# Finishing the merged node rows by fifths, and starting the neighbour sums beside the last store

**Profiler page.** One profiled execution on the slowest core, in us unless ns is written; L12 is line 12 of the kernel. 1 busy time (PEld: TensorE's weight loads), 2 busy tenths in 40 slices (PEclk: granted clock), 3 DMA queues, 4 the chain that ended last, 5 costly groups with the idle time before them and its releaser, 6 DMA issues. The chain is left out here.

```text
span 4087.8 us, 76312 instructions
## 1 busy us (share of the span) xinstructions
PE 3300.5 (81%) x24219; PEld 2212.1 (54%) x24219; DVE 2805.8 (69%) x6824; ACT 1702.7 (42%) x3682; POOL 2877.9 (70%) x2229
## 2 busy tenths in 40 slices
PE   0499999999999999995259877777777778557886
PEld 0246666666666666674236555554555555346663
DVE  3558888888888888876628755555555566478872
ACT  3254444444444444422124433333333332156651
POOL 4488888887777777423778888888888883568860
PEclk9899999999999999977579988888888887589897
DMA  2233333333333333322124433333333332112220
GB/s 58 50 65 87 81 88 86 87 86 85 88 85 84 82 87 85 71 63 74 43 50 87 83 70 72 68 68 68 67 69 72 68 69 44 36 34 44 43 48 28
DMA packets 612701, 277.99 MB, mean 68 GB/s; under 512 B 450601, under 2 KB 572877, under 8 KB 611716
## 3 DMA queue, kind: packets, MB, share of 16 engines
q1 hardware_dynamic: 263920, 103.06, 11.5%
q0 software_dynamic: 110784, 80.17, 11.2%
q10 hardware_dynamic: 237600, 89.88, 9.0%
HBM read 164.01 MB, written 106.40 MB: 66 GB/s over the span
## 5 line engine op out<-in xcount | busy, mean ns | idle before, releaser
L900 PE MATMUL L_e_ps_z<-L_e_xT,L_w_abs 128*128 128x500 f32 x2700 | 1499.9, 642 | 0.0
L825 POOL DMA_INDIRECT L_e_xs<-in_x_dram,src_idx x880 | 1192.0, 1355 | 339.3 <-issue 261.0
L825 POOL DMA_INDIRECT L_e_xs<-x_d,src_idx x820 | 1077.5, 1314 | 253.3 <-issue 249.7
L951 PEld LDWEIGHTS L_e_ps_v<-L_e_xs,L_e_p 125*128 125x128 f32 x5400 | 856.4, 203 | 628.2 <-issue 571.9
L995 ACT ACTIVATE L_e_rl<-L_e_ps_z 128x500 f32<-128x500 f32 x1350 | 793.0, 587 | 880.8 <-PE L_e_ps_z L900 880.8
L951 PE MATMUL L_e_ps_v<-L_e_xs,L_e_p 125*128 125x65 f32 x5400 | 792.9, 273 | 12.1 <-DVE L_e_acc L1179 10.6
L1179 DVE SCALAR_TENSOR_TENSOR L_e_acc<-L_e_acc,L_e_row,L_e_ps_v 128x130 f32<-128x130 f32 (+1 forms) x1440 | 450.1, 313 | 423.3 <-PE L_e_ps_v L951 282.0
L887 PE MATMUL L_e_ps_x<-ident,L_e_xs 125*64 125x125 f32 x1800 | 289.0, 286 | 309.6 <-DMA L_e_xs<-x_d,src_idx 253.1
L988 ACT ACTIVATE L_e_xT<-L_e_ps_x 128x500 f32<-128x500 f32 x450 | 264.3, 587 | 620.2 <-PE L_e_ps_x L890 603.3
L900 PEld LDWEIGHTS L_e_ps_z<-L_e_xT,L_w_abs 128*128 128x128 f32 x2700 | 426.5, 197 | 78.1 <-issue 24.5
L1162 DVE TENSOR_TENSOR L_e_p<-L_e_ohc,L_e_ae 125x640 f32<-125x640 f32 x540 | 427.4, 819 | 0.2 <-PE L_e_ps_v L951 0.2
(11 more groups left out here) (304 smaller groups left out, 3654.2 us busy)
## 6 DMA issues: line engine op xcount, KB each, us to landing
L_v_d<-L_e_acc ACTq DMA_DIRECT2D x225, 260.0 KB, 3.0
L_e_dlb<-dloc_d SPq DMA_DIRECT2D x90, 468.8 KB
L_v_d<-L_e_acc ACTq DMA_DIRECT2D x225, 130.0 KB, 2.8
L_e_xw<-x_d SPq DMA_DIRECT2D x1800, 12.0 KB
L_e_xs<-in_x_dram,src_idx POOLq DMA_INDIRECT x900
L_e_xs<-x_d,src_idx POOLq DMA_INDIRECT x900
L_e_lim<-limits_d SPq DMA_DIRECT2D x180, 39.1 KB
g_xs<-x_d,src_idx POOLq DMA_INDIRECT x240, 3.0
```

The costliest lines, as they stand in the source:

```text
L825: pool.indirect_dma_start(xs[c.slot(XR)][:, n, 0:D], None, lay.x_rows, bass.IndirectOffsetOnAxis(k.src_idx[:, u:u + 1], 0)).then_inc(gath[ ...
L900: pe.matmul(ps_z[part % ZR][:, 0:QT], lay.w_abs[:, part * 128:(part + 1) * 128], xT[q][:], start=True, stop=True).then_inc(s["z_ready"], 1)
L951: ins = pe.matmul(ps_v[u // 2 % 2][:, u % 2 * VX + v * XW:u % 2 * VX + (v + 1) * XW], p[st % 3][:, u % NQ, v, :, :].rearrange("e n h -> e ...
```

**Timings so far.**

| what | value |
|---|---|
| time, median of 3 runs | 4096.24 us (4094.41 to 4099.37) |
| the profiled execution | 4089.57 us, span 4087.8 us |
| busy share of the span | TensorE 81%, VectorE 69%, ScalarE 42%, GpSimd 70% |
| layer 1: last copy to `o` starts / store issued / next stage starts | 1928.64 / 1930.47 / 1940.72 us |
| layer 1: SyncE's wait for the store | 7.4 us |
| granted clock 1930.00 to 1940.70, 3515.00 to 3570.00, 3570.00 to 3601.00 | 0.56, 0.50, 0.50 |
| TensorE busy 3515.00 to 3570.00 | 50.93 of 55.00 us |
| dense stage: layer norm of five columns, from the first addition's start to the last product's end | 4061.95 to 4066.00 us |
| a store of 130 KB to `L_v_d`, issue to landing | 2.8 us (median) |

**Computes.**

```python
h = gatv2_layer(x, src, dst, W1l, W1r, att1, b1, N, 8)     # softmax over each node's edges, mean over heads
h = jax.nn.relu(h)
h = gatv2_layer(h, src, dst, W2l, W2r, att2, b2, N, 4)
x = _layernorm(x + h)
agg = jax.ops.segment_sum(x[src], dst, num_segments=N)     # the neighbour sums
g = relu(relu((x + agg) @ W1 + b1) @ W2 + b2) @ W3 + b3
return _layernorm(x + g)
```

**Modification.** The finish moves into the merge's loop. Each group of five columns is finished from PSUM where it was copied to `o`: with relu in layer 1; in layer 2 with the residual, the mean and the variance (`leave`), and one group later the reciprocal of the deviation and the product (`norm`), with ScalarE taking the square root in between (`roots`). Each finished fifth is stored by itself. Layer 1 still waits for the stores at the end of its block; in layer 2 that wait moves to GpSimd, ahead of its first gather in the second block of `neighbour_sums`. The second block of the merge and `o` are gone.

```diff
                 chunks(dve, LAST, body)
 
-def merge_nodes(nc, k, lay, finish):
+def merge_nodes(nc, k, lay):
 
     H = lay.H
     CK = H // 2
...
         wl = sbuf(nc, tmp, nm + "wl", [128, CK, D])
         bias = sbuf(nc, tmp, nm + "bias", [D, 1])
         oT = [sbuf(nc, tmp, f"{nm}oT{i}", [D, T]) for i in range(2)]
-        o = sbuf(nc, tmp, nm + "o", [T, NT, D])
         ps_t = [psum(nc, tmp, f"{nm}ps_t{i}") for i in range(2)]
         ps_o = [psum(nc, tmp, f"{nm}ps_o{i}") for i in range(2)]
         ps_b = [psum(nc, tmp, f"{nm}ps_b{i}") for i in range(2)]
         ps_c = psum(nc, tmp, nm + "ps_c")
         ps_s = psum(nc, tmp, nm + "ps_s")
         s = {n: semaphore(nc, k, ph + n) for n in (
-            "load", "coef", "weighted", "exp", "agg", "turned", "copied", "proj", "mean", "back", "out", "fin", "finb", "store")}
+            "load", "coef", "weighted", "exp", "agg", "turned", "copied", "proj", "mean", "back", "out", "fin", "finb", "var", "normed")}
+        lay.stored = semaphore(nc, k, lay.nm + "stored")
         gather = [semaphore(nc, k, f"{nm}gather{g}") for g in range(NT // TG)]
         with nc.Block() as block:
             @block.gpsimd
...
                     ld.start(wl[b * D:(b + 1) * D, :, :], wsrc[b])
                 ld.start(bias[:], lay.bias.unsqueeze(1), elements=True)
                 ld.wait()
+                for g in range(NT // TG):
+                    sp.wait_ge(s["normed"] if lay.norm else s["out"], g + 1)
+                    here = slice(g * TG, (g + 1) * TG)
+                    sp.dma_start(lay.next_table.rearrange("(p t) d -> p t d", t=NT)[:, here, :],
+                                 lay.next_node[:, here, :]).then_inc(lay.stored, 16)
+                if not lay.norm:
+                    sp.wait_ge(lay.stored, 16 * (NT // TG))
 
             @block.vector
             def _(dve):
...
                     coef(dve.tensor_tensor(ps_c[0:T, th(g)], flat(be, g), flat(den, g), ALU.mult))
                     coef(dve.tensor_tensor(ps_c[0:T, NT * H + g * TG * H:NT * H + (g + 1) * TG * H], flat(ga, g), flat(den, g), ALU.mult))
 
+                fin = Link(dve, s["fin"])
+
                 def leave(g):
 
+                    here = slice(g * TG, (g + 1) * TG)
+                    x = lay.next_node[:, here, :]
+                    back = ps_b[g % 2][0:T, 0:TG * D].rearrange("p (t d) -> p t d", d=D)
                     dve.wait_ge(s["back"], TG * (g + 1))
-                    dve.tensor_copy(o[:, g * TG:(g + 1) * TG, :].rearrange("p t d -> p (t d)"),
-                                    ps_b[g % 2][0:T, 0:TG * D]).then_inc(s["out"], 1)
+                    if not lay.norm:
+                        dve.tensor_scalar(x, back, 0.0, None, ALU.max).then_inc(s["out"], 1)
+                        return
+                    mean, var = lay.mean[:, here], lay.var[:, here]
+                    dve.tensor_tensor(x, lay.base[:, here, :], back, ALU.add).then_inc(s["out"], 1)
+                    dve.wait_ge(s["out"], g + 1)
+                    fin(dve.tensor_reduce(mean, x, AX.X, ALU.add))
+                    fin(dve.tensor_scalar(mean, mean, 1.0 / D, None, ALU.mult))
+                    fin(dve.tensor_tensor(x, x, mean.unsqueeze(2).to_broadcast([T, TG, D]), ALU.subtract))
+                    fin(dve.tensor_tensor(lay.sq[:, here, :], x, x, ALU.mult))
+                    fin(dve.tensor_reduce(var, lay.sq[:, here, :], AX.X, ALU.add))
+                    dve.tensor_scalar(var, var, 1.0 / D, EPS, ALU.mult, ALU.add).then_inc(s["var"], 1)
+
+                def norm(g):
+
+                    here = slice(g * TG, (g + 1) * TG)
+                    x, std = lay.next_node[:, here, :], lay.std[:, here]
+                    dve.wait_ge(s["finb"], g + 1)
+                    fin(dve.reciprocal(std, std))
+                    dve.tensor_tensor(x, x, std.unsqueeze(2).to_broadcast([T, TG, D]), ALU.mult).then_inc(s["normed"], 1)
 
                 maxima()
                 dve.wait_ge(s["exp"], 2)
...
                         dve.tensor_tensor(agg[:, t, :, :], agg[:, t, :, :], own, ALU.add).then_inc(s["agg"], 1)
                     if g:
                         leave(g - 1)
+                    if lay.norm and g >= 2:
+                        norm(g - 2)
                 leave(NT // TG - 1)
+                if lay.norm:
+                    norm(NT // TG - 2)
+                    norm(NT // TG - 1)
 
             @block.scalar
             def _(act):
...
                         act.wait_ge(s["back"], t - 1)
                     act.activation(oT[t % 2][:], ps_o[t % 2][0:D, 0:T], ACT.Identity, bias=bias[:, 0:1],
                                    scale=1.0 / H).then_inc(s["mean"], 1)
+
+                def roots(g):
+                    here = slice(g * TG, (g + 1) * TG)
+                    act.wait_ge(s["var"], g + 1)
+                    act.activation(lay.std[:, here], lay.var[:, here], ACT.Sqrt).then_inc(s["finb"], 1)
 
                 act.wait_ge(s["load"], 48)
                 exponentials()
...
                     act.activation(aggT[t % 2][:], ps_t[t % 2][:, 0:CK * T], ACT.Copy).then_inc(s["copied"], 1)
                     if t:
                         mean(t - 1)
+                    if lay.norm and t % TG == 4 and t >= 2 * TG:
+                        roots(t // TG - 2)
                 mean(NT - 1)
+                if lay.norm:
+                    roots(NT // TG - 2)
+                    roots(NT // TG - 1)
 
             @block.tensor
             def _(pe):
...
                     if t:
                         turn_back(t - 1)
                 turn_back(NT - 1)
-
-
-        with nc.Block() as block:
-            @block.vector
-            def _(dve):
-                finish(dve, Link(dve, s["fin"]), s["finb"], o)
-
-            @block.scalar
-            def _(act):
-                if lay.norm:
-                    act.wait_ge(s["fin"], 6)
-                    act.activation(lay.std[:], lay.var[:], ACT.Sqrt).then_inc(s["finb"], 1)
-
-            @block.sync
-            def _(sp):
-                sp.wait_ge(s["fin"], lay.fin_steps)
-                sp.dma_start(lay.next_table.rearrange("(p t) d -> p t d", t=NT), lay.next_node[:]).then_inc(s["store"], 16)
-                sp.wait_ge(s["store"], 16)
 
 def layer_norm(dve, link, std_ready, n, x, y, sq, mean, var, std, out):
...
                 ins.then_inc(s["picked"], 1)
 
-def neighbour_sums(nc, k, tab, table, x_node):
+def neighbour_sums(nc, k, tab, table, x_node, table_stored):
 
 
...
             with nc.Block() as block:
                 @block.gpsimd
                 def _(pool):
+                    pool.wait_ge(table_stored, 16 * (NT // TG))
                     for i in range(TURNS):
                         p = i % PQ
                         if i >= PQ:
...
                 if lay.norm:
                     lay.sq = sbuf(nc, lctx, nm + "sq", [T, NT, D])
                     lay.mean, lay.var, lay.std = (sbuf(nc, lctx, nm + v, [T, NT]) for v in ("mean", "var", "std"))
-                    lay.fin_steps = 8
-
-                    def finish(dve, link, finb, o, lay=lay):
-                        layer_norm(dve, link, finb, 0, x0[:], o[:], lay.sq[:], lay.mean[:], lay.var[:], lay.std[:],
-                                   lay.next_node[:])
-                else:
-                    lay.fin_steps = 1
-
-                    def finish(dve, link, finb, o, lay=lay):
-                        link(dve.tensor_scalar(lay.next_node[:], o[:], 0.0, None, ALU.max))
+                    lay.base = x0
                 lay.node_max = sbuf(nc, lctx, nm + "node_max", [T, NT, H])
                 lay.self_logit = sbuf(nc, lctx, nm + "self_logit", [T, NT, H])
                 with ExitStack() as ectx:
...
                     if lay.norm:
                         count_tables(nc, k, a, tab, lay)
                     edge_pass(nc, k, lay)
-                merge_nodes(nc, k, lay, finish)
+                merge_nodes(nc, k, lay)
         clear(nc, [k.sems[name] for name in sorted(set(k.sems) - before) if not name.startswith("L")])
         k.passes.close()
-        neighbour_sums(nc, k, tab, x1_d, x1)
+        neighbour_sums(nc, k, tab, x1_d, x1, lay.stored)
         tctx.close()
         dense_layers(nc, k, a, out, x1)
 
```

**Forecast.** It took the stretches behind the merges, where the chip all but stands still, as the place of gain: 4096.2 - 22.0 gained + 8.5 given back = 4082.7. Predicted 4083 us, 8 times in 10 between 4073 and 4092.

**Outcome.** The edit hardly moved the run time (-0.38%).

| | before | after |
|---|---|---|
| time, median of 7 runs each | 4096.24 us (4093.06 to 4099.37) | 4080.64 us (4078.36 to 4086.08) |
| the profiled execution | 4089.57 us, span 4087.8 us | 4078.85 us, span 4077.0 us |
| busy TensorE, VectorE, ScalarE, GpSimd | 81%, 69%, 42%, 70% | 81%, 69%, 42%, 71% |

The ratio is 0.9962 (95% interval 0.9951 to 0.9974): 15.6 us faster, between 10.7 and 20 us. The busy shares hardly move; what changed are the stretches behind the two merges and the second merge's loop.

A forecast was written before the change was run, and what follows sets the result against it.

The forecast's parts named there:

- Norm behind the last transpose: Second merge's end: only one fifth's norm remains after the last transpose, 4.3 us in place of 13.06, 8.8 less.
- The store's wait: After the second merge: the next stage no longer waits for the 781 KB store, 7.5 us less.
- Layer 1: First merge: 1.3 us of copy and whole relu saved, last store landing in about 3 us instead of 7.4; 5.7 in all.
- The loop: Second merge's loop: late square roots delay VectorE and TensorE, giving back 4.9 us, then 3.6 without table load; 8.5 in all.
- The table load: Second merge's loop: one ScalarE table load before the first square root, 1.28 us, counted within the first 4.9 us given back.
- The feared switching between tables at every root: Second merge's loop: root and means evict each other's table, 1.28 us per switch; with longer half-clock about 4105 us; slower 0.05.
- The step that was left out of the sum: Second merge, norm's end to next stage: of 9.86 us, 7.5 were store wait; the remainder got no term.
- Granted clock: TensorE's clock behind the merges, granted 0.50 across both gaps, may fall a little otherwise, some microseconds either way.

**Why the prediction was right, and where its terms were off.**

The forecast was 4083 us against 4096.24, and 4080.64 us was measured: 15.6 us faster, where 13.5 were forecast. The main cause is the stretch behind the second merge's last transpose. There the chip waited for one engine at a time, first VectorE's norm of all 25 columns and then SyncE's wait for the 781 KB store, and that stretch fell from 22.95 to 7.12 us. Layer 1's counterpart fell from 12.11 to 6.05 us, and the second merge's loop grew from 54.17 to 62.40 us. Together that is 13.7 us, inside the measured interval of 10.7 to 20 us. The 15.8 us of the second merge's stretch fall into two parts, each measured in a kernel of its own: 8.4 for finishing by fifths and 7.4 for leaving out the store's wait. The loop gives the first part back almost whole, so what the changed kernel keeps is the stores' part of layer 2 and the 6 us of layer 1.

- Norm behind the last transpose: forecast 4.3 us for one fifth in place of 13.06; measured 4.27 (3571.52 to 3575.79). Its price was taken from the dense stage's layer norm of five columns, 4.05 us, which proved a sound source. With finishing by fifths alone, and one whole store waited for as before, the stretch shrank by 8.43 us and the loop gave 8.37 back, so the kernel took 4091.1 us against 4092.1: within its noise.
- The store's wait, forecast to be worth 7.5 us in layer 2: right as the step from the old kernel, and wrong as a price of the wait in the new one. Leaving the wait out of the kernel before, and nothing else, saved 7.4 us of the stretch and 6.7 us of the time. Putting it back into the changed kernel cost only 3.3 us of the stretch (SyncE's wait was 3.4 us), since by then only the last two stores of 156 KB are under way; the time of that kernel alone, 4084.0 us against 4092.1 on its chip, would fit 3 us and 7.5 us alike. That the wait can go is shown too: the changed kernel's first gather starts at 3588.15, 12.3 us behind the last store's issue at 3575.8. Small stores and overlap each take from the same 7.5 us; their gains don't add.
- Layer 1: forecast 5.7 us, measured 6.06. The last copy and the whole relu gave way to one fifth's relu, 1.3 us as forecast. The last fifth's store was put at about 3 us from a store of 130 KB, and the wait was 2.7, where it had been 7.4.
- The loop: forecast 8.5 us given back (4.9 and 3.6; the terms listed add up to 0.1 less each time), measured 8.2, of which TensorE's two waits are 8.1 (4.8 and 3.3). The mechanism is the one forecast: VectorE asks for the square root of the first fifth at 3538.16, and ScalarE comes to it at 3541.06, 2.9 us or about one and a half tiles of 2.03 us later. ScalarE runs it in program order behind the copies and means of tiles that TensorE has yet to make. With the root placed three tiles earlier and nothing else changed TensorE's waits fell from 8.1 to 1.0 us and the loop to 55.28 us. That kernel took 4072.7 us, 19.3 below the kernel before on that chip; the changed kernel was timed on another, so the 7 us are shown by the loop and not by the times.
- The table load: forecast at 1.28 us, measured 1.283, once. The feared switching between tables at every root, which was to lead to 4105 us, did not occur: five square roots, one load in the merge, and the copies and means behind them run on. The Trainium skill, "ScalarE: Activation LUTs", section "What ACT_TABLE_LOAD costs", states about 1.38 us of drain on top of a load of about 1.283 us. The trace agrees on the load; no drain shows here, as the mean ended at 3541.04, the load began at 3541.06 and the root at 3542.36. The measurement decides: the switch cost 1.3 us.
- The step that was left out of the sum: the time from the end of the norm to the next stage, without the wait, was taken as unchanged. It had been about 2.35 us (9.86 less 7.5), and 2.85 were measured (3575.79 to 3578.64). That half microsecond is why the stretch shrank by 15.8 and not 16.3 us.
- Granted clock: forecast as a few microseconds either way, with 0.50 across both gaps. That was a misreading for layer 1, where 1930.00 to 1940.70 had 0.56, a fall from the upper level; no sum hung on it, as TensorE does nothing there. In the second merge's loop and gap it stayed at 0.50 before and after. From the neighbour sums' start to the end the profiled execution of the changed kernel took 498.4 us against 495.5. The last eight products of the neighbour sums alone took 6.85 us against 3.68, their median 1061 ns against 592; the granted clock over them was 0.53 (3971.80 to 3978.60) against 1.00 (3984.83 to 3988.50). In the two other kernels that store the table whole these products took 592 ns too (493.0 and 494.5 us to the end), in the two other that store by fifths 825 and 888 ns (498.1 and 497.6). Each is one profiled execution. The clock falls for some microseconds at several places of the neighbour sums in all six traces, and why it falls at these products in three of them was not tried. That stays open, and so does whether it belongs to the change; from these executions it is worth 2.9 us between the two kernels, and 3.7 us between the means of the three and the three. With it the spans of the two profiled executions differ by 10.8 us, at the edge of the measured interval, where the stretches alone give 13.7.

Why a 781 KB store takes 7.4 us can be read from its rows. In the kernel before, in the middle of the transfer:

```profile
3584.00:3586.00 2.00, 0.00 (x0) 0.00 (x0) 0.00 (x0) 0.00 (x0) 0.00 (x0) 0.50 0.31 118
```

The mean busy share of the 16 DMA engines is 0.31 at 118 GB/s, as if five of them worked and eleven stood still. Two small stores under way together in the changed kernel reach no more: 0.33 at 122 GB/s from 3577.00 to 3578.00. The Trainium skill, "DMA: Bandwidth & Descriptors", section "Why a DMA increments its semaphore by 16 and not by 1", says that a transfer is spread over the largest number of engines up to 16 that divides the slowest dimension on both of its sides; for 125 partitions that would be 5, an estimate by the page's rule. The trace agrees, as 5/16 is 0.31, but a mean share does not show which engines worked, and a store shaped for more engines was not tried.

**What to carry to other kernels.**

Where all compute engines are idle and one engine or one store holds a barrier, a saved microsecond is a saved microsecond, and durations of the same shapes elsewhere in the trace priced it well here; but two remedies for one wait (smaller transfers, and waiting later) are worth less together than the sum of each alone. When work moves into a pipelined loop, write down for each hand-over between engines where it stands in both programs. Here a square root whose input had been ready for a whole group of tiles cost TensorE 4.8 us of waiting, because ScalarE, which works in the order of its program, came to it 2.9 us after VectorE asked; moving that one line three tiles forward took 7 us out of the loop.

**What the runs showed of the hardware that was not expected.**

- A store of 800,000 bytes from 125 partitions kept SyncE waiting 7.4 us and one of 160,000 bytes 2.7 us. From these two, an estimate: about 1.5 us plus 136 GB/s, rough, as the rows of the large store show 109 to 131 GB/s. Two small stores issued 0.6 us apart made the last wait 3.4 us.
- The granted clock stayed at 0.50 behind the second merge although TensorE had nothing at all to do, from 3570 to 3601 in the kernel before and from 3572 to 3588 in the changed one. Behind the first merge of the changed kernel, whose last 20 us had run at 1.00, it fell with TensorE idle: 1.00 from 1930 to 1932, 0.91 to 1934, 0.50 to 1936.
